# Loading a turned, normalised row in the combine stage instead of making it again, and swapping two subtractions between GpSimd and VectorE

### What does this kernel compute?

```python
xn = layernorm(x)
# graph attention over edges: k[src] + e, q[dst], softmax over the edges of a node, sum of messages
m = xn @ W_n2m.T;  q, k, v = heads(m @ Wq.T + bq), ...;  e = heads(edge_attr @ W_edge.T @ We.T)
alpha = segment_softmax(sum(q[dst] * (k[src] + e)) * scale, dst)
out = segment_sum((v[src] + e) * alpha, dst)
x_r = m @ Wskip.T + bskip
beta = sigmoid(concat(out, x_r, out - x_r) @ Wbeta.T)
gnn = (beta * x_r + (1 - beta) * out) @ W_m2n.T
# linear attention over all nodes, 8 heads
q, k = elu(xn @ wq + bq) + 1, elu(xn @ wk + bk) + 1;  v = xn @ wv + bv
mix = (q @ (k.T @ v)) / (q . sum(k) + 1e-6) @ wo + bo
x = x + gnn + mix
x = x + layernorm(x) @ weight.T + bias
```

### What does the change do?

`attend` copies the turned row out of `psT` once more, in full precision and by halves, into `xnF`, and stores it in a table in DRAM. `combine` loads that table into `xT` and drops the normalisation, the four transposes into `psT` and the `stat` shift. ScalarE rounds `xT` to `xnT.high`; GpSimd, behind its gathers, subtracts for `xnT.low`. The subtraction for `qnT.low` moves from GpSimd to the end of VectorE's list, straight from `psN`, which now has two buffers, so that the copy `qnF` goes as well.

```diff
 # attend, SyncE
+                    near = st.back(1)
+                    if near.valid():
+                        near.wait(sp, F_copied, DC)
+                        sp.dma_start(K.turned(near.j), xnF[near.s][:].rearrange("p h c r -> p (h c r)")
+                                     ).then_inc(xT_out[near.s], 16)
 # attend, TensorE, ahead of the transposes into psT
                             pe.wait_ge(T_low, st.j * DC)
+                            pe.wait_ge(F_copied, st.j * DC)
 # attend, ScalarE
                             nc.scalar.copy(xnT[st.s].high[:, c, :], psT[c][:]).then_inc(T_high, 1)
+                        st.wait_dma_free(act, xT_out)
+                        for c in range(DC):
+                            dve_read = st.j * DC + c + 1
+                            act.wait_ge(T_low, dve_read)
+                            nc.scalar.activation(xnF[st.s][:, :, c, :], psT[c][:].rearrange("p (h r) -> p h r", h=2),
+                                                 ACT.Identity, bias=K.one[:]).then_inc(F_copied, 1)
...
 # combine, SyncE
+                    st.wait_free(sp, S["Tl"], slots=4)
+                    sp.dma_start(xT[st.slot(4)][:].rearrange("p c r -> p (c r)"),
+                                 K.turned(half_unit(st)).rearrange("p (h f) -> h p f", h=2)[st.s]
+                                 ).then_inc(xT_in[st.slot(4)], 16)
...
 # combine, GpSimd
                         gather(st.ahead(1))
+                    if st.valid():
+                        st.wait(pool, S["Th"])
+                        nc.gpsimd.tensor_tensor(xnT[st.s].low[:], xT[st.slot(4)][:], xnT[st.s].high[:], ALU.subtract
+                                                ).then_inc(S["Tl"], 1)
                     if d.valid():
                         d.wait(pool, S["ve"])
...
                         nc.gpsimd.tensor_tensor(mb[d.s][:], nm[d.s][:], rs[d.s][:], ALU.mult).then_inc(S["mb"], 1)
-                    if b.valid():
-                        b.wait(pool, S["Nh"])
-                        b.wait_free(pool, S["F"])
-                        nc.gpsimd.tensor_tensor(qnT[b.s].low[:], qnF[b.s][:], qnT[b.s].high[:], ALU.subtract
-                                                ).then_inc(S["Nl"], 1)
...
 # combine, VectorE
-                    if st.valid():
-                        st.wait(dve, S["Th"])
-                        nc.vector.tensor_tensor(xnT[st.s].low[:], psT[:], xnT[st.s].high[:], ALU.subtract
-                                                ).then_inc(S["Tl"], 1)
...
                     if b.valid():
+                        b.wait(dve, S["Nh"])
+                        nc.vector.tensor_tensor(qnT[b.s].low[:], psN[b.s][:], qnT[b.s].high[:], ALU.subtract
+                                                ).then_inc(S["Nl"], 1)
                         b.wait(dve, S["Oh"])
...
 # combine, TensorE
-                    if st.valid():
-                        st.wait(pe, S["xn"], HT)
-                        if not_first(st):
-                            pe.wait_ge(S["Tl"], st.j)
-                        turn(psT, xn[st.s], st).then_inc(S["T"], 1)
...
 # combine, ScalarE: normalise(st) is gone
-                        st.wait(act, S["T"])
+                        st.wait_dma(act, xT_in)
                         st.wait_free(act, S["q"])
                         st.wait_free(act, S["Tl"])
-                        nc.scalar.copy(xnT[st.s].high[:], psT[:]).then_inc(S["Th"], 1)
+                        nc.scalar.copy(xnT[st.s].high[:], xT[st.slot(4)][:]).then_inc(S["Th"], 1)
...
-                        nc.scalar.copy(qnF[b.s][:], psN[:]).then_inc(S["Nc"], 1)
-                        nc.scalar.copy(qnT[b.s].high[:], psN[:]).then_inc(S["Nh"], 1)
+                        nc.scalar.copy(qnT[b.s].high[:], psN[b.s][:]).then_inc(S["Nh"], 1)
```

More of the change, by code:

```diff
@@ L786, in attend @@
         xnT = [Split(t, f"at_xnT{s}", [P, DC, U]) for s in range(2)]
+        xnF = [t.sb(f"at_xnF{s}", [P, 2, DC, U // 2]) for s in range(2)]
         z1 = [t.sb(f"at_z1{s}", [P, T, D]) for s in range(2)]
@@ L808, in attend @@
         skip_added = t.sem("at_skip_added")
+        xT_out, F_copied = t.slots("at_xT_out"), t.sem("at_F_copied")
         ones_set, mr_done, xn_done, T_done, T_high, T_low, k_done, z_done, ex_done, phi_done, masked, acc_step = t.sems(
@@ L851, in body @@
                         sp.dma_start(edge_tiles(K.score_tab, late), sc[late.s][:]).then_inc(sc_out[late.s], 16)
+                    near = st.back(1)
[3 more added lines that the diff above has]
+                                     ).then_inc(xT_out[near.s], 16)
                 sweep(sp, NU, 6, 3, body, cycle=6, reach=2)
                 for s in range(2):
+                    sp.wait_ge(xT_out[s], 16 * (NU // 2))
                     sp.wait_ge(vj_out[s], 16 * (NU // 2))
@@ L1524, in combine @@
         ax = [t.sb(f"cb_ax{s}", [P, HT, C + GW]) for s in range(8)]
-        mr, xn = two("mr", [P, HT * 2]), two("xn", [P, HT, D])
+        xT = [t.sb(f"cb_xT{s}", [P, DC, HT * P]) for s in range(4)]
         xnT, qnT, xmT = [two_split(n, [P, DC, HT * P]) for n in ("xnT", "qnT", "xmT")]
-        qnF = two("qnF", [P, DC, HT * P])
         ex, pk, qn = two("ex", [P, HT, D]), two("pk", [P, HT, D]), two("qn", [P, HT, D])
@@ L1536, in combine @@
         nm, mb = two("nm", [P, HT]), two("mb", [P, HT])
-        stat_shifted = t.sem("cb_stat_shifted")
-        psT = t.psum("cb_psT", [P, DC, HT * P])
         psQ = [t.psum(f"cb_psQ{s}", [P, HT, D]) for s in range(2)]
-        psN = t.psum("cb_psN", [P, DC, HT * P])
+        psN = [t.psum(f"cb_psN{s}", [P, DC, HT * P]) for s in range(2)]
         psO = t.psum("cb_psO", [P, HT * P])
@@ L1546, in combine @@
         x_in, skip_in, agg_in = t.slots("cb_x_in", 8), t.slots("cb_skip_in", 8), K.agg_in
-        edge_in, y_out = t.slots("cb_edge_in", 4), t.slots("cb_y_out")
-        names = ("mr xn T Th Tl q ex phi pk nrm nre rn qn N Nc Nh Nl gs ge gb beta dif db o O Oh Ol F x1 bn mv ve rs "
+        edge_in, y_out, xT_in = t.slots("cb_edge_in", 4), t.slots("cb_y_out"), t.slots("cb_xT_in", 4)
+        names = ("Th Tl q ex phi pk nrm nre rn qn N Nh Nl gs ge gb beta dif db o O Oh Ol F x1 bn mv ve rs "
                  "xm M Mh Ml Y y nm mb").split()
@@ L1600, in body @@
                 def body(st):
-                    a, b, d = st.back(2), st.back(3), st.back(5)
+                    a, d = st.back(2), st.back(5)
                     if st.static and st.j == 0:
@@ L1718, in body @@
                                                 ).then_inc(S["Ol"], 1)
-                shifts = K.stat[:].rearrange("p u (t a) -> p u t a", a=2)[:, :, :, 1]
-                nc.vector.tensor_scalar(shifts, shifts, 1.0, None, ALU.add).then_inc(stat_shifted, 1)
                 sweep(dve, 2 * NU, 8, 8, body, cycle=8)
@@ L1761, in body @@
                         b.wait(pe, S["qn"])
-                        if not_first(b):
-                            pe.wait_ge(S["Nh"], b.j)
-                        turn(psN, qn[b.s], b).then_inc(S["N"], 1)
+                        b.wait_free(pe, S["Nl"])
+                        turn(psN[b.s], qn[b.s], b).then_inc(S["N"], 1)
                         b.wait(pe, S["o"])
@@ L1799, in _ @@
             def _(act):
[L1800 to L1809, removed]
                 def body(st):
                     a, b, d, m = st.back(1), st.back(3), st.back(5), st.back(6)
-                    if st.static and st.j == 0:
-                        normalise(st)
                     if st.valid():
-                        st.wait(act, S["T"])
+                        st.wait_dma(act, xT_in)
                         st.wait_free(act, S["q"])
                         st.wait_free(act, S["Tl"])
-                        nc.scalar.copy(xnT[st.s].high[:], psT[:]).then_inc(S["Th"], 1)
+                        nc.scalar.copy(xnT[st.s].high[:], xT[st.slot(4)][:]).then_inc(S["Th"], 1)
                     if a.valid():
@@ L1841, in body @@
                         nc.scalar.copy(oT[b.s].high[:], psO[:]).then_inc(S["Oh"], 1)
-                    if st.ahead(1).valid():
-                        normalise(st.ahead(1))
                     if d.valid():
@@ L1857, in body @@
                                                  scale=beta[c.s][:, n:n + 1]).then_inc(S["db"], 1)
-                act.wait_ge(stat_shifted, 1)
                 sweep(act, 2 * NU, 8, 6, body, cycle=8)
@@ L1881, in __init__ @@
         self.pos_tab = dram("pos_tab", (N, LINE), I32)
+        self.xT_tab = dram("xT_tab", (NU, P, DC * U))
         self.score_tab, self.wgt_tab = dram("score_tab", (EP, H)), dram("wgt_tab", (WR, EP), BF16)
@@ L1915, in stat_at, with turned @@
         return self.stat[:, bass.ds(j, 1), :].rearrange("p a b -> p (a b)")
[L1917 to L1921, removed]
+    def turned(self, u):
+        if isinstance(u, int):
+            return self.xT_tab[u]
+        return self.xT_tab[bass.ds(u, 1), :, :].rearrange("a p f -> (a p) f")
     def cols_at(self, cols, j, lo=0, hi=None):
```

### Where does the old version spend its time?

How to read it: one execution, slowest core, us unless ns; L and a number is a source line. 1 busy time by engine, 2 the same in 40 slices (tenths; PEclk the granted TensorE clock), 3 DMA queues, 4 the chain that set the end, 5 groups by cost and what they waited for, 6 DMA issues and landing times. The chain is left out here.

```text
span 3235.1 us, 81192 instructions
## 1 busy us (share of the span) xinstructions
PE 2969.6 (92%) x19862; PEld 2681.7 (83%) x19862; DVE 2935.2 (91%) x8688; ACT 1962.1 (61%) x4144; POOL 2361.2 (73%) x2686
## 2 busy tenths in 40 slices
PE   3999999799999999999738869999999999999999
PEld 2766667798888888888625569999999999999998
DVE  6999999788888888888789969999999999999998
ACT  2767676222222222222237768888888888888886
POOL 3777776677777777777424468888888888888885
PEclk8999999899999999999869989999999999999999
DMA  5777776666666666666338833334444344444442
GB/s 165 258 252 254 255 256 231 209 198 190 190 194 195 190 190 190 193 193 194 102 119 269 270 113 118 118 118 119 119 119 119 119 117 119 118 118 115 119 119 80
DMA packets 331141, 543.83 MB, mean 168 GB/s; under 512 B 85686, under 2 KB 155022, under 8 KB 330962
## 3 DMA queue, kind: packets, MB, share of 16 engines
q1 hardware_dynamic: 272450, 433.96, 40.6%
q0 software_dynamic: 56448, 104.73, 14.1%
q10 hardware_dynamic: 2192, 4.56, 0.4%
HBM read 330.13 MB, written 214.24 MB: 168 GB/s over the span
## 5 line engine op out<-in xcount | busy, mean ns | idle before, releaser
L867 POOL DMA_INDIRECT at_kv<-kv_tab,at_idx x392 | 398.0, 1015 | 120.1 <-issue 119.1
L1595 POOL DMA_INDIRECT cb_ax<-run_tab,cb_last_edge x392 | 385.9, 984 | 136.1 <-issue 114.6
L873 POOL DMA_INDIRECT at_qd<-q_tab,at_idx x392 | 372.7, 951 | 119.5 <-issue 114.6
L1063 ACT ACTIVATE at_ex<-at_z,minus_one 128x512 f32<-128x512 f32 x196 | 141.9, 724 | 432.6 <-DVE at_z L914 432.6
L1033 PE MATMUL at_acc<-at_xn,at_phi 128*128 128x257 f32 x1568 | 371.9, 380 | 0.0
L231 POOL DMA_INDIRECT pos_tab<-pj_number,pj_pos x294 | 291.7, 992 | 81.9 <-issue 50.7
L185 PE MATMUL at_psK<-mixks_high,at_xnT_low 128*128 128x386 f32 x784 | 298.1, 380 | 37.7 <-DVE at_z L914 37.1
L1033 PEld LDWEIGHTS at_acc<-at_xn,at_phi 128*128 128x128 f32 x1568 | 288.5, 190 | 32.7
L1848 ACT ACTIVATE cb_xm<-cb_x,cb_mb,cb_rs 128x256 f32<-128x256 f32 x392 | 214.6, 595 | 142.2 <-POOL cb_mb L1614 142.2
L186 PE MATMUL at_psK<-mixks_low,at_xnT_high 128*128 128x386 f32 x784 | 266.5, 340 | 0.0
L187 PE MATMUL at_psK<-mixks_high,at_xnT_high 128*128 128x386 f32 x784 | 266.1, 339 | 0.0
(11 more groups left out here) (293 smaller groups left out, 10843.6 us busy)
## 6 DMA issues: line engine op xcount, KB each, us to landing
pj_x<-in_x_dram SPq DMA_DIRECT2D x98, 512.0 KB
kv_tab<-pj_pr SPq DMA_DIRECT2D x98, 512.0 KB
at_x<-in_x_dram SPq DMA_DIRECT2D x98, 512.0 KB
cb_x<-in_x_dram SPq DMA_DIRECT2D x196, 256.0 KB, 2.8
out_dram<-cb_y SPq DMA_DIRECT2D x196, 256.0 KB
skip_tab<-at_skip SPq DMA_DIRECT2D x98, 258.0 KB
cb_ax<-skip_tab SPq DMA_DIRECT2D x196, 129.0 KB, 3.0
q_tab<-pj_pr SPq DMA_DIRECT2D x98, 256.0 KB
```

Of the source, the lines that this page charges most:

```text
L867: nc.gpsimd.indirect_dma_start(out=kv[st.slot(6)][:, n, :], out_offset=None, in_=K.kv_tab[:, :], in_offset=bass.IndirectOffsetOnAxis(ap=id ...
L873: nc.gpsimd.indirect_dma_start(out=qd[st.slot(6)][:, n, :], out_offset=None, in_=K.q_tab[:, :], in_offset=bass.IndirectOffsetOnAxis(ap=idx ...
L1595: nc.gpsimd.indirect_dma_start(out=ax[st.slot(8)][:, n, 0:C], out_offset=None, in_=K.run_tab[:, :], in_offset=bass.IndirectOffsetOnAxis(ap ...
```

### What were the times without the change?

| | |
|---|---|
| median of 3 runs | 3234.9 us (3233.63 to 3238.19) |
| profiled execution, its time and its span | 3237.1 us, 3235.1 us |
| busy over the span: TensorE, VectorE, ScalarE, GpSimd | 92%, 91%, 61%, 73% |
| edge stage, 1000 to 1500 us: busy TensorE, VectorE, ScalarE, GpSimd | 480.70, 419.30, 140.77, 381.54 us |
| the same window: DMA | 191 GB/s, busy share 0.65 |
| combine, 2200 to 2700 us: DMA | 118 GB/s, busy share 0.41 |

### What did the forecast say?

It took a loop through GpSimd and ScalarE to bound each combine half unit: 7.33 less 6.80 us is 0.53 us, times 196 is 104 us more. It predicted 3340 us, 8 times in 10 between 3300 and 3390.

### What happened to the run time?

New time over old: 1.0635, so slower.

The changed kernel takes 3443.68 us (median of 4 runs, 3441.41 to 3444.28); the kernel before took 3236.55 us in the same comparison. The ratio is 1.0635, 95% interval 1.0622 to 1.0648: 207 us slower, about twice the 104 us that were forecast, and outside the range of 3300 to 3390 us.

What follows compares the result with a forecast made beforehand.

Steps and rivals of the forecast that it cites:

- the direction: Whole kernel: slower, chance 0.89, against faster 0.06 and within 0.2% 0.05.
- VectorE's list would not get shorter, and relieving the others would bring nothing: Combine: VectorE swaps one subtraction for another of the same form; work taken off TensorE and ScalarE gains nothing.
- The loop itself: Combine: GpSimd's earlier subtraction closes a 7.33 us round through ScalarE, against 6.80 us per half unit, adding 104 us.
- Nothing for the edge stage: Edge stage: two extra ScalarE copies and a 512 KB store per unit cost nothing, ScalarE being busy 140.8 of 500 us.
- the way to the other side: Combine: shorter GpSimd operations keep the round under 6.80 us, ending near 3230 us; chance of faster 0.06.

### Why the direction was right and the size wrong

**The main cause.** The change put a 1.3 us subtraction of GpSimd ahead of cb_rs and cb_mb, two tiny operations that ScalarE's cb_xm waits for. That closed a loop in each step of combine, which no engine's busy time shows: cb_o, two gathers, the subtraction, cb_rs, cb_mb, then on ScalarE cb_xm and the scaling of cb_dif, and back to cb_o. With only that subtraction moved back behind cb_mb, the changed kernel took 3246.73 us instead of 3443.68 us, and a step fell from 7.749 to 6.742 us. With the subtraction left in its new place, but cb_dif scaled ahead of cb_xm on ScalarE, it took 3261.21 us. And the same move alone, made in the kernel before, brought that one to 3487.18 us, where VectorE's tiny cb_ve, which by its timing the subtraction holds up, adds to it.

**VectorE's list would not get shorter, and relieving the others would bring nothing: right.** With the loop undone, VectorE is full again (499.09 of 500 us) and the step is the one of before, 6.742 against 6.746 us, though four transposes, a normalisation and a copy are gone.

**The loop itself: right, its links and their order as the trace after shows them.** What failed is its sum. The forecast was a round of 7.33 us against a step of 6.80 us, 0.53 us more; measured were 7.749 against 6.746 us, 1.003 us more. Term by term, by the step of the changed kernel from 2604.34 us on:

| term | forecast, us | measured, us |
|---|---|---|
| start of cb_o to end of second gather (2604.34 to 2607.67) | 3.20 | 3.33 |
| subtraction, to the start of cb_rs (2607.67 to 2608.93) | 1.29 | 1.26 |
| cb_rs, gap, cb_mb (to 2610.04) | 1.09 | 1.11 |
| handover to cb_xm | 0.04 | 0.04 |
| cb_xm and cb_dif on ScalarE (2610.08 to 2611.76) | 1.67 | 1.68 |
| handover back to cb_o (2611.76 to 2612.03) | 0.04 | 0.27 |
| round | 7.33 | 7.69 |

The largest miss is the handover from ScalarE back to GpSimd, set at about 0.04 us like the one in the other direction. The profile before held a better row: cb_rs waited 0.27 us for VectorE's cb_nm, although cb_nm ended (2505.20 us) just as GpSimd's second gather did:

```profile
2505.03 0.17 DVE L1688 TENSOR_SCALAR cb_nm<-cb_mv 128x2 f32<-128x2 f32 x1
```

That wait was a handover to GpSimd and was read as slack. The second miss is the gathers' stretch, taken from one favourable step (0.13 us); in the mean of 2200 to 3200 us it took 3.29 us before and 3.35 us after. The rest is 0.06 us by which the mean step of 7.749 us exceeds the one in the table, and 0.05 us in the step of the kernel before, which was counted from VectorE's instructions in one window (6.80 us) and is 6.746 us by cb_mb's starts.

That mean hides a term that the sum did not have. In the first 49 steps, of 8.07 us each, VectorE's two-column cb_ve lasted about as long as GpSimd's subtraction beside it (median 1406 ns), and cb_rs waited 17.4 us in all for what follows cb_ve. The later steps, without it, took 7.72 us, and a few at the very end less.

The Trainium skill, "Perfetto Trace Analysis", section "Summary: the profiler window per engine type", says that the reported span of a VectorE or ScalarE instruction leaves out the passing on of its semaphore. The trace agrees in so far as 0.27 us between the end of ScalarE's cb_dif and the start of cb_o belong to no operation of either engine; how much of them is the semaphore's it does not separate.

**Nothing for the edge stage: wrong.** The forecast counted the extra copies and the store as free, because the engine that makes the copies was idle most of the time. The stage ended 8.5 us later. With the store made twice it ended 9.2 us later again, while GpSimd's kv gathers, issued back to back through the stage, grew from 398.0 to 405.0 and 409.7 us. So most of the cost fell on GpSimd's gathers, which the forecast did not look at, and not on the engine that got the work. What the rest is due to stays open, as no run made the copies without the store.

**GpSimd's operations running shorter beside a less busy VectorE, the way to the other side: did not happen.** The subtraction took 1290 ns before and 1303 ns after.

The Trainium skill, "Perfetto Trace Analysis", section "Identifying the Most-Contended Engine", says to take the engine with the highest occupancy and to work on that one first, TensorE being judged by other measures, its weight loads among them. Before the change this named VectorE (498.23 of 500 us, against 492.74 of weight loads), which set the step. After it, between 2700 and 3200 us, the highest is still VectorE (451.58 of 500 us), while the loop runs through GpSimd (362.51) and ScalarE (268.86): here the measurement decides, and the waits and the chain named the cause.

### What carries over to other kernels?

When an operation moves within one engine's list, write down which signals leave that engine later because of it, and follow each until it comes back to the same engine in the same step; the round's length, handovers included, is a floor of the step, and an engine with room (here 72% busy) can be in it. Take each term as a mean over many steps, and take a handover from a row in the same direction: what looks like a short wait just behind another operation's end may be the handover itself. Such a loop can be opened in either place, by putting the filler work where the engine waits anyway (3246.73 us) or by letting the other engine answer first (3261.21 us). And read a stage in several stretches before its mean is explained: this one held steps of 8.07 and of 7.72 us, with different engines in the chain.

### What did the runs show of the hardware that was not expected?

By its timing, a GpSimd subtraction of 128x512 from SBUF held back a VectorE operation of two columns. In the kernel before with the subtraction moved, cb_ve (128x2) started 0.04 us ahead of it by the records and ended 0.04 us after it, 1.39 us against 0.23 us; its mean between 2200 and 3200 us was 1397 ns, in the kernel before 228 ns. In the changed kernel its median was 1406 ns in the first 48 steps and 166 ns later; between the two lies a step in which GpSimd's second gather came 1.89 us late and cb_ve ran ahead of the subtraction, in 0.16 us. The operations of VectorE around it, the larger ones that read or write PSUM among them, kept their lengths (cb_y 675 ns in the kernel before, 674 ns with the subtraction moved).

The Trainium skill, "SBUF — State Buffer", section "SBUF: two separate sides", calls the port pair that VectorE and GpSimd share an exclusive lock: of a GpSimd operation and a VectorE operation in a two-port mode (or with two inputs in SBUF, where the GpSimd operation reads SBUF), whichever starts first has the pair for the whole instruction, and the other fully blocks. That cb_ve ends when the subtraction ends agrees with that; that cb_ve is the one to wait, although by the records it started first, does not come out of them, and no run here changed the form of cb_ve to test it. Where the small operation fell in time beside the other engine's long one, cb_rs waited 0.34 us a step for what follows it in the kernel before with the subtraction moved, and 0.36 us in the first 48 steps of the changed kernel.
